# A two-layer transformer with mixture-of-experts feed-forwards: both attention layers run as one pipeline of sixteen batches, with the first feed-forward inside it

**Profile.** One profiled execution on the slowest core, in us unless ns is written; L12 is line 12 of the kernel. 1 busy time (PEld: TensorE's weight loads), 2 busy tenths in 40 slices (PEclk: granted clock), 3 DMA queues, 4 the chain that ended last, 5 costly groups with the idle time before them and its releaser, 6 DMA issues.

```text
span 622.6 us, 10105 instructions
## 1 busy us (share of the span) xinstructions
PE 481.6 (77%) x3431; PEld 359.2 (58%) x3431; DVE 333.7 (54%) x938; ACT 239.1 (38%) x561; POOL 216.9 (35%) x284
## 2 busy tenths in 40 slices
PE   0165599999999799867788867956879999877455
PEld 0154377777767567644555644535679999654233
DVE  6947456665666101244666787625246666545171
ACT  0010255565656454310143433414235555534222
POOL 3990033333333200030334432586700000188830
PEclk9999889999999889955789998987669999987666
DMA  4019532232330023603010211212112221131120
GB/s 137 0 56 248 154 106 92 76 100 56 104 107 6 3 68 106 269 35 112 12 51 19 67 40 31 68 60 85 57 54 69 69 69 49 31 106 51 43 63 17
DMA packets 51296, 45.88 MB, mean 74 GB/s; under 512 B 4952, under 2 KB 46320, under 8 KB 51248
## 3 DMA queue, kind: packets, MB, share of 16 engines
q1 hardware_dynamic: 47568, 36.41, 20.0%
q0 software_dynamic: 2240, 4.53, 2.7%
q10 hardware_dynamic: 1440, 4.33, 1.8%
HBM read 26.24 MB, written 19.01 MB: 73 GB/s over the span
## 4 chain that ended last, share of the span: by engine, by line
PE 44%; DVE 16%; POOL 15%; issue 8%; DMA 8%; SPq 4%; ACT 3%; POOLq 0%; DVEq 0%; ACTq 0%
POOL xs L738 5%; PE ps_P L1462 4%; PE ps_N L1606 4%; DVE XN L967 4%; POOL PT L679 4%; PE ps_S L1443 4%; PE ps_P L1616 3%; PE ps_M L1684 3%; PE ps_M L1616 3%; PE ps_N L1413 3%; DMA scm<-MS 3%; DVE NM L1016 3%; POOL XN L747 2%; POOL GT L747 2%; PE ps_M L1540 2%
## 5 line engine op out<-in xcount | busy, mean ns | idle before, releaser
L808 ACT ACTIVATE PT<-ps_S 128x512 f32<-128x512 f32 x192 | 112.7, 593 | 128.8 <-PE ps_S L1443 128.1
L1016 DVE TENSOR_REDUCE NM<-ps_N 128x2 f32<-128x512 f32 (+1 forms) x192 | 127.8, 684 | 63.6 <-PE ps_N L1413 62.2
L679 POOL TENSOR_SCALAR_AFFINE_SELECT PT<-PT 128x512 f32<-128x512 f32 x128 | 78.4, 638 | 153.1 <-ACT PT L808 152.9
L1413 PE MATMUL ps_N<-STK 96*128 96x256 f32 (+1 forms) x256 | 107.8, 466 | 0.0
L1443 PE MATMUL ps_S<-STK 100*128 100x128 f32 (+5 forms) x352 | 91.4, 339 | 16.2 <-ACT PT L808 11.2
L1409 PE MATMUL ps_N<-maskb,identb 128*128 128x256 bf16 (+1 forms) x192 | 65.0, 339 | 24.5 <-DMA STK<-scr 14.7
L1462 PE MATMUL ps_P<-PT,VA 128*32 128x256 f32 (+1 forms) x1024 | 62.5, 368 | 24.5 <-POOL PT L679 24.3
L1443 PEld LDWEIGHTS ps_S<-STK 104*128 104x128 f32 (+1 forms) x352 | 64.1, 208 | 25.5 <-ACT PT L808 13.6
L1462 PEld LDWEIGHTS ps_P<-PT,VA 128*32 128x32 f32 x1024 | 29.2, 118 | 53.7 <-issue 26.6
L1413 PEld LDWEIGHTS ps_N<-STK 96*128 96x128 f32 x256 | 55.0, 215 | 5.8 <-issue 1.4
L721 POOL TENSOR_TENSOR ROT<-ROT 128x256 f32<-128x256 f32 (+1 forms) x16 | 11.3, 730 | 111.8 <-DVE ROT L1045 111.8
(11 more groups left out here) (193 smaller groups left out, 855.7 us busy)
## 6 DMA issues: line engine op xcount, KB each, us to landing
STK<-scr SPq DMA_DIRECT2D x96, 96.0 KB
scr<-XQ SPq DMA_DIRECT2D x24, 256.0 KB, 2.2
ROT<-in_L_ffn_W SPq DMA_DIRECT2D x16, 256.0 KB, 3.0
EW<-in_moe ACTq DMA_DIRECT2D x8, 512.0 KB, 6.7
scr<-XQ SPq DMA_DIRECT2D x24, 128.0 KB, 2.2
xs<-zero SPq DMA_DIRECT2D x1, 2496.0 KB, 13.3
GT<-xs SPq DMA_DIRECT2D x9, 256.0 KB, 2.9
ysl<-xd SPq DMA_DIRECT2D x9, 256.0 KB, 2.3
```

What stands on the lines that cost most here:

```text
L679: last = pool.affine_select(out=v, in_=v, compare_op=ALU.is_ge, fill=0.0, base=0, pattern=[[0, 4], [1, P]], channel_multiplier=-1)
L808: act.activation(PT[:, g, r, :], bank[s][:], ACT.Exp, scale=SCALE).then_inc(exp_ok, 1)
L1016: dve.tensor_reduce(NM[b % 2][:, h, qt, :].rearrange("q (p c) -> q c p", p=2)[:, slots[0]:slots[-1] + 1, :], bank[s][:].rearrange("q (c p ...
L1413: last = mm(s[:, 2 * w_ * i:2 * w_ * (i + 1)], stk[0:QK_ROWS, c, P * qt:P * (qt + 1)], stk[0:QK_ROWS, k_slots(L, c, 2 * h, 2), 0:w_], star ...
```

**Timings so far.**

| stage | from, to (us) | PE busy | DVE busy | PEclk |
|---|---|---|---|---|
| start, layer 0 steps 0 to 3 | 0 to 111 | 61.33 | 71.57 | see page |
| layer 0 steps 4 to 8 and part of 9 | 111 to 211 | 91.95 | 58.97 | 1.00 |
| end of layer 0, first feed-forward | 211 to 256 | 44.05 | 4.28 | 0.89 |
| layer 1 steps 2 and 3, part of 4 | 310 to 390 | 64.04 | 57.50 | 0.93 |
| second feed-forward | 450 to 535 | 81.25 | 52.97 | 0.93 |
| layer 1 steps 7 and 8 | 535 to 592 | 39.42 | 22.49 | 0.78 |
| layer 1 steps 9 and 10, end | 592 to 623 | 16.48 | 13.98 | 0.61 |

**Reference program.**

```python
xn = _layernorm(x)
x = x + _L0_attn_ref(xn, ...) + _L0_ffn_ref(xn, Wr, W1, b1, W2, b2)
xn = _layernorm(x)
x = x + _L1_attn_ref(xn, ...) + _L1_ffn_ref(xn, ln_scale, ln_bias, router_w, router_b, up_w, up_b, down_w, down_b)

def _L0_ffn_ref(x, ...):              # K = 2, capacity = 40
    probs = softmax(x @ Wr); topk_probs, topk_experts = top_k(probs, K)
    pos = running count of the tokens sent to the same expert of this sequence; keep = pos < capacity
    h = relu(buf @ W1 + b1); y = h @ W2 + b2          # buf: the kept tokens, by expert and slot
    return sum over K of y at the token's slot * keep * topk_probs

def _L1_ffn_ref(x, ...):
    xn = norm(x) * ln_scale + ln_bias
    top_w, top_idx = top_k(xn @ router_w.T + router_b, 2); top_w = softmax(top_w)
    return sum over experts of gate * (gelu(x @ up_w[e].T + up_b[e]) @ down_w[e].T + down_b[e])
```

**Patch.** The two plans become one of 2·8 + 3 = 19 steps, in which batch x of the pipeline is batch x mod 8 of layer x div 8, so that step 8 begins layer 1 while the last three batches of layer 0 are still under way. The slots of layer 0's feed-forward (`disp`, `dsm`, `dse`) are made for four batches in each of steps 1 and 2, the loop over its experts runs after step 2, and the gated matrices (`gt`) follow one batch per step from step 3; for them `disp` computes the dispatch matrix a second time, as `DM` holds one batch. `py`, `po`, `px`, `pl` run for one batch per step, in steps 4 to 11. Each `pl` now also finishes its logits and their top 2. Slots and the first scatters are in step 12, the rest of the scatters in step 13, then the second feed-forward, and the gathers are spread over steps 14 to 16; each batch's sum waits only for its own part of them. The buffers of both feed-forwards share one tile (`LATE`), with `GT` for two batches instead of eight. The store that clears `xs` in DRAM moves from step 0 to behind the first feed-forward, and the loads of the second one's weights move to steps 10 and 11.

```diff
+FFN_AFTER, MOE_AFTER = 2, 13
+
+
+def attention_plan():
 
 
     plan = []
-    for t in range(NB + 3):
-        a, b, c, d = (x if 0 <= x < NB else None for x in (t, t - 1, t - 2, t - 3))
+    for t in range(2 * NB + 3):
+        a, b, c, d = (divmod(x, NB) if 0 <= x < 2 * NB else None for x in (t, t - 1, t - 2, t - 3))
+        g, e = (x if 0 <= x < NB else None for x in (t - 3, t - 4))
 
         def add(kind, batch, *rest):
             if batch is not None:
-                plan.append((kind, L, batch, *rest))
-
-        if L == 1 and t == 0:
-            plan += [(k, L, b) for k in ("py", "po", "px", "pl") for b in range(2)]
-        e, e2 = (2 * t, 2 * t + 1) if L == 1 and 0 < t < NB // 2 else (None, None)
+                plan.append((kind, *batch, *rest))
+
+        def ffn0(kind, batch, *rest):
+            if batch is not None:
+                plan.append((kind, 0, batch, *rest))
+
+        def layer1(kind, batch):
+            if batch is not None:
+                plan.append((kind, 1, batch))
+
         for u in range(12):
             if u == 0:
                 add("qk", a)
                 add("hi", a)
-            if u == (0 if L == 0 else 1):
+            if a and u == a[0]:
                 add("lo", a)
+            if t == 1 and u == 0:
+                plan += [("cum",), ("keys",)]
+            if t == 3 and u == 0:
+                plan.append(("rcon",))
+            if t in (1, 2) and u % 3 == 1:
+                ffn0("disp", 4 * (t - 1) + u // 3)
             add("nat", b, u)
             add("st", c, u // 3, u % 3)
             add("max", b, u)
             add("exp", c, u // 3, u % 3)
             if u % 3 == 2:
                 add("msk", c, u // 3)
+            if t in (1, 2) and u % 3 == 2:
+                ffn0("dsm", 4 * (t - 1) + u // 3)
+                ffn0("dse", 4 * (t - 1) + u // 3)
+            if t in (10, 11) and u % 3 == 0:
+                plan.append(("ew", 4 * (t - 10) + u // 3))
             if u == 0:
                 add("pv", d, 3)
             if u == 1:
@@ -158,62 +175,56 @@
                 add("vev", a)
                 add("otr", d)
                 add("norm", d)
-                if L == 0 and t == 0:
+                if t == 0:
                     plan += [("lg",), ("route",)]
-                if L == 0 and t == 1:
-                    plan += [("cum",), ("keys",)]
-            if L == 1 and t == 4 and u in (0, 2, 4, 6):
-                plan.append(("r1" + "abcd"[u // 2],))
-            if L == 1 and t == 4 and u == 8:
-                plan += [("rank",), ("slots",)]
-            if L == 1 and t in (5, 6) and u % 3 == 2:
-                plan += [("scat", i) for i in range(2 * (4 * (t - 5) + u // 3), 2 * (4 * (t - 5) + u // 3) + 2)]
-            if L == 1 and t in (7, 8) and u % 3 == 2:
-                plan += [("back", i) for i in range(2 * (4 * (t - 7) + u // 3), 2 * (4 * (t - 7) + u // 3) + 2)]
-            if L == 1 and t == 9 and u in (0, 2, 4, 6, 8):
-                plan += [("yc", b) for b in {0: (0, 1), 2: (2,), 4: (3,), 6: (4,), 8: (5,)}[u]]
-            if L == 1 and t == 10 and u in (2, 4):
-                plan.append(("yc", 6 + (u - 2) // 2))
+            if t == NB + 4 and u in (0, 1):
+                plan.append(("r1" + "cd"[u],))
+            if t == NB + 4 and u == 4:
+                plan.append(("rank",))
+            if t == NB + 4 and u == 5:
+                plan.append(("slots",))
+            if t == NB + 4 and u in (5, 8, 11):
+                plan += [("scat", i) for i in range(2 * (u // 3 - 1), 2 * (u // 3 - 1) + 2)]
+            if t == NB + 5 and u % 3 == 2:
+                plan += [("scat", i) for i in range((6, 9, 11, 14, 16)[u // 3], (6, 9, 11, 14, 16)[u // 3 + 1])]
+            if NB + 6 <= t < NB + 9 and u % 3 == 2:
+                k = 4 * (t - NB - 6) + u // 3
+                plan += [("back", i) for i in range(NT * k // 12, NT * (k + 1) // 12)]
+            if t == NB + 8 and u in (6, 8):
+                plan.append(("yc", u // 2 - 3))
+            if t == NB + 9 and u in (0, 2, 4, 6, 7, 9):
+                plan.append(("yc", {0: 2, 2: 3, 4: 4, 6: 5, 7: 6, 9: 7}[u]))
             if u == 4:
-                add("py", e)
-                if L == 0:
-                    add("disp", b)
+                layer1("py", e)
+                ffn0("disp", g)
+                ffn0("gm", g)
             if u == 5:
                 add("ott", d)
-                add("po", e)
-            if u == 7:
-                add("py", e2)
-            if u == 8:
-                add("po", e2)
+                layer1("po", e)
             if u == 6:
                 add("oev", d)
                 add("mxt", b, 0)
                 add("mrow", b, 0)
-                if L == 0:
-                    add("dsm", b)
-                    add("dse", b)
             if u == 7:
                 add("proj", d)
             if u == 8:
                 add("res", d)
                 add("pv", c, 0)
-                if L == 0:
-                    add("gt", b, 0)
-                    add("gte", b, 0)
+                ffn0("gt", g, 0)
+                ffn0("gte", g, 0)
             if u == 9:
                 add("pv", c, 1)
-                add("px", e)
-                if L == 0:
-                    add("gt", b, 1)
-                    add("gte", b, 1)
+                layer1("px", e)
+                ffn0("gt", g, 1)
+                ffn0("gte", g, 1)
             if u == 10:
                 add("ocp", c, 0)
-                add("pl", e)
-                add("px", e2)
+                layer1("pl", e)
             if u == 11:
                 add("pv", c, 2)
-                add("pl", e2)
-        if L == 1 and t == 6:
+        if t == FFN_AFTER:
+            plan.append(("ffn",))
+        if t == MOE_AFTER:
             plan.append(("moe",))
     return plan
...
-        DM = sb("DM", [P, TPB, E0, CAP])
-        GM = sb("GM", [P, TPB, E0, CAP])
-        GT = sb("GT", [P, NB, 3, T])
-        xd = sb("xd", [P, NB, E0, CAP])
-
-
-        PTf = PT[:, :, :, :].rearrange("p a b c -> p (a b c)")
+        LATE = sb("LATE", [P, 8448])
+
+        def late(at, n):
+            return LATE[:, at:at + n]
+
+        ys = late(0, 3 * P).rearrange("p (k c) -> p k c", k=3)
+        F_H = [late(1280 * i, HC * NSLOT) for i in range(2)]
+        GT = [late(2560 + 768 * i, 768).rearrange("p (k t) -> p k t", k=3) for i in range(2)]
+        xd = late(4096, NB * NSLOT).rearrange("p (b e n) -> p b e n", b=NB, e=E0)
+        DM = late(6656, TPB * NSLOT).rearrange("p (q e n) -> p q e n", q=TPB, e=E0)
+        GM = late(7296, TPB * NSLOT).rearrange("p (q e n) -> p q e n", q=TPB, e=E0)
...
+        Y1 = late(0, NT * C).rearrange("p (i c) -> p i c", c=C)
...
-        plan0 = attention_plan(0)
-
-        at = plan0.index(("pv", 0, NB - 1, 3))
-        plan0, tail = plan0[:at], plan0[at:]
-        plan1 = attention_plan(1)
-        plan1 = [("rcon",)] + plan1[:2] + tail[:2] + plan1[2:4] + tail[2:6] + plan1[4:6] + tail[6:] + plan1[6:]
+        plan = attention_plan()
...
+            at, to = plan.index(("ffn",)), plan.index(("moe",))
+            attention(plan[first:at])
+            ffn()
+            sp.wait_ge(va_ok, NV)
+            sp.dma_start(xs.rearrange("(j p) c -> p j c", p=P), zero[:, None, :].broadcast_to((P, NTILE, C))).then_inc(xs_zero, 16)
+            attention(plan[at:to])
             moe()
-            attention(plan1[at:])
+            attention(plan[to:])
 
...
-            def dispatch(b):
-
-                if b > 0:
+            def dispatch(b, again):
+
+                if not again and b > 0:
                     await_full(dve, "M0", ("dsm", 0, b - 1))
+                if again:
+                    dve.wait_ge(xd_ok, NB)
+                if again and b > 0:
                     dve.wait_ge(gm_ok, b)
                 for q in range(TPB):
...
                 await_full(dve, f"M{b % 2}", ("pl", 1, b))
-                dve.tensor_copy(lg[:, s, :].rearrange("p a e -> p (a e)"), bank[f"M{b % 2}"][:, 0:2 * E1]).then_inc(lg1_ok, 1)
+                dve.wait_ge(rstdc_ok, b + 1)
+                dve.wait_ge(mvc_ok, b + 1)
+                dve.wait_ge(rc_ok, 1)
+                link(dve.tensor_tensor(dlt[:, s, :], bc(mv2[:, s, 0:1]), bc(rc[:, 0:1, :]), ALU.mult))
+                dve.tensor_tensor(ex[:, s, :], bank[f"M{b % 2}"][:, 0:2 * E1].rearrange("p (a e) -> p a e", e=E1), dlt[:, s, :],
+                                  ALU.subtract).then_inc(lg1_ok, 1)
+                dve.wait_ge(lg1_ok, b + 1)
+                link(dve.tensor_tensor(dlt[:, s, :], ex[:, s, :], bc(rstd2[:, s, None]), ALU.mult))
+                link(dve.tensor_tensor(lg[:, s, :], dlt[:, s, :], bc(rc[:, 1:2, :]), ALU.add))
+                for i in (2 * b, 2 * b + 1):
+                    last = dve.max(top[:, i, :], lg[:, i, :])
+                link(last)
+                for i in (2 * b, 2 * b + 1):
+                    last = dve.max_index(tix[:, i, :], top[:, i, :], lg[:, i, :])
```

(147 more changed lines are left out.)

135 lines of the change are left out of this document (41 added, 94 removed).

**Outcome.** The kernel now needs 10.2% less time.

The changed kernel takes 563.88 us, the median of 4 executions (558.3 to 566.48), against 627.49 us for the kernel before; the ratio is 0.898, 95% interval 0.889 to 0.906. Its profiled execution has a span of 564.7 us where the one before had 622.6, so 57.9 us are to be found in the traces. (That execution took 566.5 us, the longest of the four.)

A forecast was written before the change was run, and what follows sets the result against it. Bound by order, not one engine. Steps 0 to 2 end near 95, feed-forward 133, step 3 152, steps 4 to 7 236, 8 to 11 324, scatters 396, second feed-forward 481, tail about 94: 575; predicted 576 us, 555 to 602.

The forecast's parts named there:

- the pipeline empties and refills between the layers: Joint of the layers: steps 8, 9 and 10 of layer 0 and 0 to 2 of layer 1 become three full steps.
- the feed-forward keeps its price wherever it stands: First feed-forward, moved behind step 2: it keeps its 36 us, as nothing runs beside it.
- the one from step 12 to the end of the scatters: Slots 18 us into step 12, then a GpSimd scatter queue of 52 us, leading from 324 to 396 us.
- A step of layer 0 with one chain: Steps 4 to 7: 21 us each, 18.3 and a batch of norm and router, ending at 236 us.
- one of layer 1: Steps 8 to 11: 22 us each, below the 25.7 of a layer 1 step with two such batches, ending at 324.
- Step 3: The step behind the first feed-forward: from 133 us to 152 us.
- The tail's price: Behind the second feed-forward: one step more, the same 32 gathers, three steps' masks between; about 94 us instead of 88.
- The way to end slower: `py`–`po`–`px`–`pl` chain, hopping between four in-order engines, sharing two PSUM banks: eight steps at 30 us, 643 us; slower: 0.04.

**Why the prediction was right, and where its steps were off.**

The prediction was 576 us, within 555 to 602, by filling the pipeline's empty steps at the joint of the layers; 563.9 us were measured. The direction and the mechanism hold, but the overlap at the joint was worth 22.8 us of the 63.6, and a larger source was not named. The sum was above the profiled span by 10 us, and in its tail two errors cancelled.

**The main cause.** 63.6 us were gained, and taking the change apart puts the gain in three places behind a first step that gains nothing. First, with the first feed-forward moved to step three and layer 1 in its old order, the kernel took 630.9 us against 627.2 before. That kernel already had the sums wait for the gathers in four parts, which shortened its tail by 9 us, so the move by itself cost about 13; its 36 us of TensorE stay on the path, but it lets the rest happen. (1) With layer 1's norms and router also put one batch per step into layer 0's steps and layer 1's first ones, and each batch's top 2 done there, it took 596.0 us: 34.8 gained by the medians, 28.1 between the two profiled executions. (2) With the two layers also overlapped it took 573.3 us: 22.8 gained. (3) With slots and second feed-forward one step earlier as well, which is the whole change, 563.9: 9.4 gained. With the layers apart and all else as in the change the kernel took 586.4, which confirms (2): 22.6. In (1) two things change, the place of the norms and their spreading; no run separates them, but with two batches in every other step and all else as in the change 34.2 us were lost, so spreading is a large part.

**That the pipeline empties and refills between the layers** was right. From batch 7's projection in layer 0 to the projection of layer 1's batch 3 it took 132.9 us without the feed-forward and takes 84.1 now, with TensorE 92% busy at the full clock where it had been 69% busy at a granted 0.66. The Trainium skill, "Perfetto Trace Analysis", section "Optimization Strategy", says that a kernel whose busiest engine changes over time may gain by interleaving those stretches; the runs agree, as the overlap of the layers gave 22.8 us. In this stretch, 48.8 us shorter than before, the layers apart give back 25.8 (109.9 against 84.1 us). The other 23 go with (1), which the prediction did not name as a source: it carried the norms and the router only as a cost, a batch in each step of 21 or 22 us.

**That the feed-forward keeps its price wherever it stands** was right: 36.0 us before (220.0 to 256.0), 36.1 after (96.0 to 132.1, the next projection).

**The sum, term by term.** Forecast and measured: the feed-forward at 95 and 96.0, its end at 133 and 132.1; step 4 at 152 and 154.1; step 8 at 236 and 234.4; step 12 at 324 and 319.5; end of the scatters at 396 and 386.2; next projection behind the second feed-forward at 481 and 473.9; end at 575 and 564.7. The term most out of size is the one from step 12 to the end of the scatters: 72 us by the forecast (18 to the first scatter, 52 for the queue, and 2 more that none of its terms gives), 66.7 measured (15.1 and 51.6). A step of layer 0 with one chain was put at 21 us and took 21.7 in step 4 and 19.2 to 20.1 in steps 5 to 7; one of layer 1 was put at 22 and took 20.3 to 22.0. The tail, put at 94, took 90.8. Step 3, put at 19, took 22.0. At its start TensorE waits for the router's constants, which VectorE makes only then, and from 137 to 140 us it runs at a granted clock of 0.50; the store that clears the scatter buffer is issued at 123.8 us, lands after 11.1, and so runs mostly beside the feed-forward.

```profile
135.48 0.36 PE L1539 MATMUL ps_M<-rwS,consts 128*128 128x8 f32 x2 [2.26 <-DVE rwB L1125]
```

**The tail's price** was read from the old tail as if the gathers alone paced it. With slots, feed-forward and gathers in their old steps, the stretch behind the second feed-forward's first tile took 157.3 us, while the kernel before needed 166.6 for the same order of work: there all sums waited for the last of 32 gathers and came after it, in a row. Splitting that wait into four gave 9 us back by these traces, and the forecast put nothing for it. Against it, the one step more behind the second feed-forward was put at 6 us and took 13: from the next projection to the end 90.8 us with five steps there and 77.9 with four, both with the split wait. That 94 came near 90.8 is luck, as the two errors nearly cancel.

**The way to end slower** named in the prediction, the chain of additions, norm, transposes and logits holding each step to 30 us, did not occur with one batch per step (19.2 to 22.0 us in steps 5 to 11) but is what happens with two: in steps 5, 7, 9 and 11, with all else as in the change, those steps took 28.6 to 30.4 us and the kernel 598.1. The expectation that spreading the chains would be worth little, as TensorE fills the steps either way, was wrong by 34 us. With the top 2 taken out of these steps and done in bulk 589.8 us remained, so the linked small operations are under half of it: steps 5 to 11 took 143.7 us with one batch per step, 178.3 with two, and 162.6 with two and the top 2 in bulk. What remains is read from the trace: the second batch's normalised rows stand on VectorE behind the first batch's logits, TensorE waits for them, and in two of the four steps its clock falls to 1.2 GHz behind that wait. No run varied the distance between the two chains alone.

**What to carry to other kernels.**

An early move of a stage that gains nothing alone can be what makes the next stage's work available in time; judge it by what it lets overlap. Spread a chain that hops between in-order engines over as many steps as there are, with enough other work between its links: half as many steps with twice the work cost more here (34.2 us) than separating the layers (22.6 us). Where many transfers feed sums, let each sum wait for its own part.

**What the runs showed of the hardware.**

The lower clock came after short waits too, but not each time. In the run with two norm chains per step and the top 2 in bulk, TensorE waited in step 7 0.35 us ahead of the first batch's transposes, 0.47 us behind them and 0.87 us ahead of the second batch's, and the next sixteen P·V matmuls took 1.51 us where they had taken 0.86 earlier in the step:

```profile
233.65 0.86 PE L1481 MATMUL ps_P<-PT,VA 128*32 128x256 f32 x16
...
238.11 0.41 PE L1570 MATMUL ps_M<-consts,XN 128*128 128x128 f32 x2 [0.87 <-DVE XN L1157]
...
239.34 1.51 PE L1481 MATMUL ps_P<-PT,VA 128*32 128x256 f32 x16
```

In step 5 of the same run the same three waits (0.36, 0.47 and 0.87 us) left the clock at 1.00:

```profile
195.65 0.41 PE L1570 MATMUL ps_M<-consts,XN 128*128 128x128 f32 x2 [0.87 <-DVE XN L1157]
...
196.73 0.86 PE L1481 MATMUL ps_P<-PT,VA 128*32 128x256 f32 x16
```

What made the difference is open. The granted clock was 0.94 over step 7 and 0.91 over the one after it, against 1.00 in each of steps 5 to 10 of the changed kernel. The Trainium skill, "TensorE: Matmul & The Clock Gate", section "HAM oscillation — how this bites in real kernels", describes an array that falls to the lower clock again and again where waits for transfers come between bursts of matmuls; in this trace the clock fell so in two of the four steps with two chains, though the waits were for VectorE and ScalarE and shorter than those of the page's example.
